# Gated attention with a mixture of experts, one core: the program written out by chunk, a new opening and end, and filler transposes on TensorE

## Chip, core and metric

One core of a Trainium2 chip runs the kernel. The metric is the device time of one execution in microseconds (us). The kernel before took 265.57 us (median of 3 runs, 264.99 to 266.82).

## What is computed

The input x holds 32 x 128 tokens of 128 features. Each of the 128 positions has an index into 32 context matrices. Attention here is one 128x128 product per position; then come a shared expert and 15 routed ones, of which each token keeps three.

```python
# x: (32, 128, 128)   ctx: (32, 128, 128)   layer_idx: (128,)
w = weight[layer_idx]
xattn = jnp.einsum('bsd,sod->bso', x, w)
...
shared = jax.nn.relu(xt @ sW1 + sb1) @ sW2 + sb2
probs = jax.nn.softmax(xt @ router_W + router_b, axis=-1)
top_p, top_i = jax.lax.top_k(probs, 3)
cw = zeros.at[arange(n)[:, None], top_i].set(top_p)
h = jax.nn.relu(jnp.einsum('nd,edh->neh', xt, eW1) + eb1)
ye = jnp.einsum('neh,ehd->ned', h, eW2) + eb2
routed = jnp.einsum('ned,ne->nd', ye, cw)
...
x = x + jnp.tanh(g_xattn[0]) * xattn(_layernorm(x), itok, ctx)
x = x + jnp.tanh(g_ffn[0]) * ffn(_layernorm(x))
```

All is fp32. Each big product is made from three matmuls in a reduced fp32 format: an operand is split into a rounded high part and the rest (hi and lo), and hi x hi, hi x lo and lo x hi are summed.

## The kernel before

The 4096 tokens are worked in 8 chunks of 512 (16 positions of 32 batch rows). An order of instructions for each engine is written out by hand; the engines meet at semaphores. A chunk goes through two preparations and then the experts.

Preparation A of a chunk: layer norm statistics of x (VectorE `stats1`, `means1`, GpSimd `rsqrt1`, VectorE `shifts1`), normalization (ScalarE `norm1`), transposes (TensorE `transpose_xn`, ScalarE `copy_xnT`), the product with the context matrix of each position (`cross`; SyncE, called SP, has gathered the 16 matrices of the chunk with `gather`), the addition (`add_cross`), statistics and normalization again (`stats2_of`, `rsqrt`, `shifts2`, `norm2`).

Preparation B: transposes (`transpose_xn2`), split into x2_hi and x2_lo (`hi_x2`, `lo_x2`), the router's product, softmax, choice of three and gates (`shift_logits`, `exps`, `probabilities`, `top_three`, `gates`), gates transposed (`transpose_gates`, `copy_gates`) and spread over all partitions by way of DRAM (SP: `write_gates`, `spread_gates`, in four groups of experts). In the first chunk the gates of six experts are spread on TensorE instead (`spread_directly`, `copy_spread`).

The experts' loop has 16 steps u. In step u TensorE makes `first(c, u)` (three matmuls into one of four z banks) and `second` of the expert of five steps before (three matmuls summed into `y_bank`); in between VectorE makes t from z (`scale`), ScalarE t_hi, and GpSimd or, for four experts of 16, VectorE t_lo (`low`). Eight t slots rotate. Behind step 4 the sum of the chunk before is closed with an offset product (`finish_y`), ScalarE copies it (`copy_y`), TensorE transposes it (`transpose_y`) and VectorE adds it to x (`add_y`); SP stores it (`store`). During the experts of chunk c, preparation B of chunk c+1 and A of chunk c+2 run, each piece at the step that the dictionaries A_USUAL, B_USUAL, A_FIRST and B_FIRST name. Statistics of x are made for all late chunks during chunk 0. Chunks 1 to 4 run as a hardware loop of two bodies, executed twice.

Ahead of the experts there is an opening: the 32 context matrices are transposed, weights are split, and chunks 0 and 1 are prepared. For chunk 0 the context product is `cross_first`, which reads the matrices in place. Every first product waits behind the gates of chunk 0.

## Time and profile before

| | before |
|---|---|
| runs, us | 264.99, 265.57, 266.82 |
| profiled execution, span in us | 264.0 |
| mean granted TensorE clock | 0.954 |
| TensorE busy | 237.7 us (90%) |
| VectorE busy | 198.2 us (75%) |
| ScalarE busy | 135.6 us (51%) |
| GpSimd busy | 150.5 us (57%) |
| chain that ended last | TensorE 59%, VectorE 14%, GpSimd 7% |

The profile is of one execution. Its times start at the first instruction. PE is TensorE (PEld its weight loads), DVE VectorE, ACT ScalarE, POOL GpSimd, SP the engine that issues most DMAs; a q behind a name is the engine's sequencer. L441 is line 441 of the kernel. TensorE's matmuls overlap: what one costs in a row of them is the distance of their starts, not the duration shown. "PEclk" is the granted share of the full clock of 2.4 GHz, with 0.5 standing for 1.2 GHz.

### The profile page before, as it was taken

The page shows a single profiled execution, that of the slowest core. Times are in us where ns is not written, and L with a number is a line of the kernel's source. Part 1 is how long each engine was busy: PE and PEld are TensorE (multiplying, and loading weights), DVE is VectorE, ACT ScalarE, POOL GpSimd, SP SyncE. Part 2 cuts the span into 40 slices and gives each one's busy share as a digit, 9 for nine tenths or more (in the row PEclk, how much of TensorE's full clock was granted, in tenths as well). Part 3 has the DMA queues.
Part 4 walks back from the last instruction along what each step waited for, and adds up shares of the span by engine and source line. Part 5 has one row for each costly group of instructions (what it writes and reads, how often), then busy time and mean ns, then how long its engine had stood idle before and what let it go on. Part 6 is the DMA issues. An engine that isn't in the chain of part 4 may idle for free.

```text
span 264.0 us, 5117 instructions
## 1 busy us (share of the span) xinstructions
PE 237.7 (90%) x1297; PEld 191.5 (73%) x1297; DVE 198.2 (75%) x556; ACT 135.6 (51%) x259; POOL 150.5 (57%) x128
## 2 busy tenths in 40 slices
PE   0886559897999999999999999999999989999992
PEld 0786547665877888788878887888888868887881
DVE  4356885999996988698859976997698868766641
ACT  1454407834565377537752775277537544444430
POOL 5106332656765468546853685369547855675760
PEclk9998555997999999999999999999999999999999
DMA  6999923930993069706960696059406911770101
GB/s 169 240 273 227 212 81 95 322 108 13 344 312 94 12 188 351 258 12 192 363 235 9 175 369 245 8 171 367 176 15 206 357 66 44 260 338 2 41 1 40
DMA packets 32423, 46.14 MB, mean 175 GB/s; under 512 B 3833, under 2 KB 26394, under 8 KB 29458
## 3 DMA queue, kind: packets, MB, share of 16 engines
q1 hardware_dynamic: 32016, 45.77, 55.2%
q10 hardware_dynamic: 386, 0.13, 0.3%
q8 instruction: 8, 0.13, 0.2%
q14 instruction: 13, 0.11, 0.1%
HBM read 36.21 MB, written 2.34 MB: 146 GB/s over the span
## 4 chain that ended last, share of the span: by engine, by line
PE 59%; DVE 14%; POOL 7%; issue 7%; SPq 5%; ACT 4%; DMA 2%; ACTq 0%; DVEq 0%; POOLq 0%
PE y_bank L441 9%; PE z L441 9%; PE y_bank L442 9%; PE y_bank L443 8%; PE z L443 8%; PE z L442 8%; POOL t_lo L426 6%; DVE t_all L989 2%; PE att_bank L470 2%; ACT xn L686 2%; SPq L317 2%; DVE bn L842 2%; DMA x_sb<-in_x 2%; DVE shift L858 1%; PE flip_bank L495 1%
## 5 line engine op out<-in xcount | busy, mean ns | idle before, releaser
L426 POOL TENSOR_TENSOR t_lo<-t_all,t_hi 128x512 fp32r<-128x512 f32 x96 | 125.6, 1316 | 76.4 <-ACT t_hi L755 67.4
L755 ACT ACTIVATE t_hi<-t_all 128x512 fp32r<-128x512 f32 x128 | 79.4, 628 | 91.7 <-DVE t_all L989 81.9
L989 DVE SCALAR_TENSOR_TENSOR t_all<-z,neg_b1T,gates_all 128x512 f32<-128x512 f32 x120 | 87.6, 745 | 26.1 <-PE z L443 22.5
L441 PE MATMUL z<-x_hi,w_hi 128*128 128x512 f32 x128 | 54.9, 429 | 0.0
L441 PE MATMUL y_bank<-t_hi,w_hi 128*128 128x512 f32 x128 | 51.8, 404 | 1.3 <-ACT y_sb L731 1.3
L443 PE MATMUL z<-x_hi,w_lo 128*128 128x512 f32 x128 | 51.5, 402 | 0.0
L442 PE MATMUL y_bank<-t_lo,w_hi 128*128 128x512 f32 x128 | 51.1, 399 | 0.0
L442 PE MATMUL z<-x_lo,w_hi 128*128 128x512 f32 x128 | 51.0, 399 | 0.0
L443 PE MATMUL y_bank<-t_hi,w_lo 128*128 128x512 f32 x128 | 50.8, 397 | 0.0
L998 DVE TENSOR_TENSOR t_lo<-t_all,t_hi 128x512 fp32r<-128x512 f32 x32 | 25.7, 802 | 7.1 <-ACT t_hi L755 6.9
L390 POOL TENSOR_TENSOR rstd<-var_eps,minus_half 128x4 f32<-128x4 f32 x16 | 17.1, 1066 | 24.4 <-DVE var_eps L853 14.5
L441 PEld LDWEIGHTS y_bank<-t_hi,w_hi 128*128 128x128 f32 x128 | 24.1, 188 | 8.7 <-ACT y_sb L731 2.1
L686 ACT ACTIVATE xn<-x_sb,shift,rstd 128x128 f32<-128x128 f32 (+1 forms) x64 | 27.4, 483 | 4.7 <-DVE shift L858 4.7
L443 PEld LDWEIGHTS z<-x_hi,w_lo 128*128 128x128 f32 x128 | 24.6, 192 | 6.1
L441 PEld LDWEIGHTS z<-x_hi,w_hi 128*128 128x128 f32 x128 | 24.7, 193 | 5.6 <-issue 1.0
L443 PEld LDWEIGHTS y_bank<-t_hi,w_lo 128*128 128x128 f32 x128 | 24.3, 190 | 5.9
L442 PEld LDWEIGHTS y_bank<-t_lo,w_hi 128*128 128x128 f32 x128 | 24.4, 190 | 5.5
L442 PEld LDWEIGHTS z<-x_lo,w_hi 128*128 128x128 f32 x128 | 24.8, 194 | 4.2
L591 PE MATMUL z<-ident,gates_all 128*128 128x128 f32 x32 | 7.0, 398 | 7.7 <-DMA gates_all<-in_ctx 7.7
L591 PEld LDWEIGHTS z<-ident,gates_all 128*128 128x128 f32 x32 | 6.0, 212 | 8.3 <-issue 6.6
L961 DVE SCALAR_TENSOR_TENSOR out_sb<-small_bank,scales,x_sb 128x512 f32<-128x512 f32 x8 | 5.9, 741 | 5.1 <-PE small_bank L582 5.0
L511 PE MATMUL small_bank<-router_parts,x_hi 128*128 128x32 f32 x32 | 7.6, 263 | 2.3 <-ACT x_hi L708 1.5
(102 smaller groups left out, 243.1 us busy)
## 6 DMA issues: line engine op xcount, KB each, us to landing
gates_all<-gates_scratch SPq DMA_DIRECT2D x15, 1024.0 KB, 7.3
gates_all<-gates_scratch SPq DMA_DIRECT2D x8, 1280.0 KB, 7.4
ctx_of_pos<-ctxT SPq DMA_DIRECT2D x112, 64.0 KB, 4.9
gates_all<-gates_scratch SPq DMA_DIRECT2D x7, 512.0 KB, 4.3
gates_all<-in_ctx SPq DMA_DIRECT2D x4, 512.0 KB, 8.1
out_dram<-out_sb SPq DMA_DIRECT2D x32, 64.0 KB, 1.7
x_sb<-in_x SPq DMA_DIRECT2D x4, 384.0 KB, 9.2
gates_all<-in_L_ffn_eW SPq DMA_DIRECT2D x1, 960.0 KB, 6.4
```

Source lines behind the costliest of these rows:

```text
L390: pool.tensor_tensor(rstd, veps, minus_half[:, 0:veps.shape[-1]], ALU.pow).then_inc(rsd, 1)
L426: pool.tensor_tensor(t_lo[n][:, :], t[n], t_hi[n][:, :].bitcast(F32), ALU.subtract).then_inc(t_lo_made_pool, 1)
L441: nc.tensor.matmul(ps_out, wh, xh, start=start, stop=False)
L442: nc.tensor.matmul(ps_out, wh, xl, start=False, stop=False)
L443: return nc.tensor.matmul(ps_out, wl, xh, start=False, stop=stop)
L511: nc.tensor.matmul(small_bank[:, i * 2 * NE:(i + 1) * 2 * NE], x2_hi[p][:, sl], router_parts[:, :, :].rearrange("p h e -> p (h e)"), start ...
L591: mm = nc.tensor.transpose(z[m % Z_BANKS][:, i * P:(i + 1) * P], ctx_raw[:, m * TILES + i, :], ident[:, :])
L686: last = nc.scalar.activation(dst[:, i, :], x_sb[:, at, :].rearrange("p a d -> p (a d)"), ACT.Identity, bias=nmr[:, own], scale=rstd[:, own])
L755: nc.scalar.activation(t_hi[n][:, :], t[n], ACT.Copy).then_inc(t_hi_made, 1)
L961: nc.vector.scalar_tensor_tensor(out_sb[p][:, :, :].rearrange("p i d -> p (i d)"), small_bank[:, :], scales[:, 1:2], x_of(c), ALU.mult, AL ...
L989: nc.vector.scalar_tensor_tensor(t[n], z[u % Z_BANKS][:, :], neg_b1T[:, u:u + 1], gates_all[:, u - 1, :], ALU.max, ALU.mult).then_inc(t_re ...
L998: nc.vector.tensor_tensor(t_lo[n][:, :], t[n], t_hi[n][:, :].bitcast(F32), ALU.subtract).then_inc(t_lo_made_dve, 1)
```

## The change

Loops and their register arithmetic are gone: all eight chunks are written out, each with a plan of its own (chunks 0, 1 and 2 have special ones). The opening is another: the context comes in contiguous rows of 4 KB (its transposed copies are written in strides for it), weights come and are split in smaller pieces, chunk 0 is prepared in two halves and normalized on VectorE, its first five first products and one second product stand ahead of or beside its gates, and the six directly spread gates go through one bank. Statistics of x are made two chunks ahead. GpSimd adds the epsilon and makes t_lo of all experts (in the last chunk three are VectorE's). In the usual plan xn's transposes move from step 3 to 4, the cross product from 4 to 6, its addition from 5 to 8, and the transposes and addition of y from 6 and 7 to 10 and 11. The last chunk's output is copied, transposed, added and stored in halves. `keep_awake(n, bank)` transposes the identity n times into a bank that nobody reads: 14 times ahead of the context transposes, 4 times behind each of their eight banks, and 10, 20 and 4 times around the transposes of chunk 0's two halves. In the diff below a long part of TensorE's program is shown without its removed lines.

```diff
-    A_USUAL = dict(norm1=0, transpose1=3, copy1=3, cross=4, add=5, stats2=7, rsqrt2=9, shift2=10, norm2=10)
...
+
+
+    AB_1 = dict(add=1, stats2=2, rsqrt2=2, shift2=4, norm2=4, transpose2=6, hi=6, lo=7, router=8, logits=8, exps=8,
+                choose=9, transpose3=13, copy3=12)
+    A_2 = dict(stats1=5, means1=6, rsqrt1=7, shift1=8, norm1=8, transpose1=10, copy1=10, cross=12, add=13, stats2=14)
+    AB_2 = dict(rsqrt2=0, shift2=1, norm2=1, transpose2=4, hi=4, lo=5, router=6, logits=6, exps=6, choose=7,
+                transpose3=11, copy3=10)
+    A_3 = dict(stats1=2, means1=3, rsqrt1=4, shift1=5, norm1=5, transpose1=7, copy1=7, cross=9, add=10, stats2=11,
+               rsqrt2=13, shift2=14, norm2=14)
+    B_3 = dict(transpose2=1, hi=1, lo=2, router=4, logits=4, exps=4, choose=5, transpose3=9, copy3=8)
+    LATE = dict(stats1=13, means1=14, rsqrt1=15)
+    A_USUAL = dict(shift1=0, norm1=0, transpose1=4, copy1=4, cross=6, add=8, stats2=9, rsqrt2=11, shift2=12, norm2=12)
     B_USUAL = dict(transpose2=0, hi=0, lo=1, router=3, logits=4, exps=4, choose=5, transpose3=9, copy3=8)
-
-    A_FIRST = dict(norm1=2, transpose1=5, copy1=5, cross=6, add=7, stats2=8, rsqrt2=10, shift2=11, norm2=11)
-    B_FIRST = dict(shift2=0, transpose2=2, hi=1, lo=2, router=4, logits=4, exps=4, choose=5, transpose3=9, copy3=8)
-
-    Y_COPY, Y_TRANSPOSE, Y_ADD = LAG - 1, 6, 7
-
-    def plan(c, left=NCHUNK):
-
-        A, B = (A_FIRST, B_FIRST) if c[1] == 0 else (A_USUAL, B_USUAL)
-        return [(after(c), B)] * (left > 1) + [(after(after(c)), A)] * (left > 2)
+    Y_COPY, Y_TRANSPOSE, Y_ADD = LAG - 1, 10, 11
+
+    def plan(c):
+        if c == 0:
+            return [(1, AB_1), (2, A_2)]
+        if c == 1:
+            return [(2, AB_2), (3, A_3), (4, LATE)]
+        return [(c + 1, B_3 if c == 2 else B_USUAL)] * (c + 1 < NCHUNK) + [(c + 2, A_USUAL)] * (c + 2 < NCHUNK) +\
+            [(c + 3, LATE)] * (c + 3 < NCHUNK)
...
+    def dve_lo(c):
+        return [11, 13, 15] if c == LAST else []
...
+    W1_LO_DVE = [(0, 4)]
+    W1_LO_POOL = [(4, 6), (6, 8), (8, 10), (10, 12), (12, 14), (14, 16)]
+    W2_LO_POOL = [(0, 2), (2, 4), (4, 6), (6, 8)]
...
+            load_x(sp, 0)
             for n in range(CTX_LOADS):
-                sp.dma_start(ctx_raw[:, n * per:(n + 1) * per, :],
-                             ctx_w[n * per:(n + 1) * per].rearrange("m o d -> o m d")).then_inc(ctx_loaded[n], 16)
+                rows = ctx_w.rearrange("m o d -> (m o) d")[n * ROWS * P:(n + 1) * ROWS * P, :]
+                sp.dma_start(ctx_raw[:, n, :, :].rearrange("p j d -> p (j d)"),
+                             rows.rearrange("(p j) d -> p (j d)", j=ROWS)).then_inc(ctx_loaded[n], 16)
+            load_x(sp, 1)
+            sp.dma_start(w1_raw[:, 0, :], sW1).then_inc(w1_loaded[0], 16)
+            sp.dma_start(w1_raw[:, 1:8, :], eW1[0:7].rearrange("e d h -> d e h")).then_inc(w1_loaded[0], 16)
             sp.dma_start(b1rows[0:E, :], eb1).then_inc(biases_loaded, 16)
...
+            gather(1)
+            load_x(sp, 3)
+            write_gates(0)
+
+            sp.wait_ge(w1_lo_dve, len(W1_LO_DVE))
+            sp.wait_ge(w1_lo_pool, len(W1_LO_POOL))
+            sp.wait_ge(ctx_transposed, CTX_BANKS)
+            spread_gates(0, range(DIRECT, len(GROUP)))
+            gather(2)
+            for c in range(4, NCHUNK):
+                load_x(sp, c)
+            for c in range(NCHUNK):
+                if c + 3 < NCHUNK:
+                    gather(c + 3, range(0, POS // 2))
+                if c > 0:
+                    store(c - 1)
+                if c + 1 < NCHUNK:
+                    write_gates(c + 1)
+                    spread_gates(c + 1, range(0, len(GROUP) - 1))
+                if c + 3 < NCHUNK:
+                    gather(c + 3, range(POS // 2, POS))
+                if c + 1 < NCHUNK:
+                    spread_gates(c + 1, range(len(GROUP) - 1, len(GROUP)))
...
-            def rsqrt(veps, rstd, ve, rsd, turn):
-
-                pool.wait_ge(ve, turn)
-                pool.tensor_tensor(rstd, veps, minus_half[:, 0:veps.shape[-1]], ALU.pow).then_inc(rsd, 1)
...
+            def rsqrt1(c):
+                pool.wait_ge(ln1_mean_var, c + 1)
+                if c > 2:
+                    pool.wait_ge(ln1_done, 2 * (c - 2))
+                elif c > 0:
+                    pool.wait_ge(xn_early, c)
+                pool.tensor_scalar(var_eps1[:, :], mean_var1[:, :, 1], EPS, None, ALU.add).then_inc(ln1_var_eps, 1)
+                pool.wait_ge(ln1_var_eps, c + 1)
...
+            def first_of_all():
+
+                pe.wait_ge(first_hi, 2)
+                pe.wait_ge(w1_hi_made, 1)
+                nc.tensor.matmul(z[0][:, :], w1_hi[:, 0, :], x2_hi[0][:, :], start=True, stop=False)
+                router(0)
+                nc.tensor.matmul(z[0][:, :], w1_hi[:, 0, :], x2_lo[0][:, :], start=False, stop=False)
+                pe.wait_ge(w1_lo_dve, 1)
+                nc.tensor.matmul(z[0][:, :], w1_lo[:, 0, :], x2_hi[0][:, :], start=False, stop=True)\
+                  .then_inc(z_done, 1)
...
             def spread_directly(e):
 
                 if e == 0:
                     pe.wait_ge(selector_made, 1)
                     pe.wait_ge(gatesT_parts_copied, 1)
-                if e == 1:
-                    pe.wait_ge(x1_ready, 2)
-                if e >= 2:
-                    pe.wait_ge(direct_gate_copied, e - 1)
-                nc.tensor.matmul(direct_bank[e % 2][:, :], selector[:, e:e + 1].to_broadcast([PARTS_ROWS, P]),
+                else:
+                    pe.wait_ge(direct_gate_copied, e)
+                nc.tensor.matmul(flip_bank[:, :], selector[:, e:e + 1].to_broadcast([PARTS_ROWS, P]),
                                  gatesT_parts[0][:, :], start=True, stop=True).then_inc(gate_spread_direct, 1)
 
...
+            def keep_awake(n, bank):
+
+                for _ in range(n):
+                    nc.tensor.transpose(bank[:, 0:P], ident[:, :], ident[:, :])
 
             pe.wait_ge(ident_made, 2)
+            keep_awake(8, y_bank)
             pe.wait_ge(idx_ready, 1)
             at = nc.values_load_multi_w_load_instructions(
                 idx[0:1, 0:POS], engines=(pe.engine,), min_val=0, max_val=NMAT - 1,
                 skip_runtime_bounds_check_because="brought into range on the chip")[1]
+            keep_awake(6, y_bank)
+            for m in range(CTX_BANKS):
+                transpose_ctx(m)
+                keep_awake(4, y_bank)
+                if m == 3:
+                    transpose_xn(0)
+            cross_first(0)
+            pe.wait_ge(biases_loaded, 64)
+            nc.tensor.transpose(BIAS_BANK[:, 0:NE], b1rows[:, :], ident[0:NE, 0:NE])
+            nc.tensor.transpose(BIAS_BANK[:, NE:2 * NE], b2rows[:, :], ident[0:NE, 0:NE])\
+              .then_inc(biases_transposed, 1)
+            cross_first(1)
+            transpose_xn(1)
+            keep_awake(10, z[1])
+            transpose_first(0)
+            keep_awake(20, z[1])
+            transpose_first(1)
+            keep_awake(4, z[1])
+            first_of_all()
+            for u in range(1, 5):
+                first(0, u)
+            offsets()
+            transpose_gates(0)
+            second(0, 0)
+            spread_directly(0)
+            cross(1)
+            spread_directly(1)
+
+            for c in range(NCHUNK):
                 for u in range(NE):
+                    if c > 0 or u > 4:
+                        first(c, u)
+                    if c == 0 and u == 5:
+                        transpose_offsets()
+                    if c == 0 and 1 <= u <= 4:
+                        spread_directly(u + 1)
+                    if u >= LAG and (c > 0 or u > LAG):
                         second(c, u - LAG)
+                    elif c > 0 and u < LAG:
+                        second(c - 1, NE + u - LAG)
...
+            for u in range(NE - LAG, NE - 1):
+                second(LAST, u)
+            finish_y(LAST)
+            second(LAST, NE - 1, last=True)
+            transpose_y_last(0)
+            transpose_y_last(1)
...
+            act.wait_ge(y_done, LAST + 1)
+            act.wait_ge(y_transposed, LAST)
+            for half in range(2):
+                own = slice(half * HALF, half * HALF + HALF)
+                nc.scalar.activation(y_sb[:, own], y_bank[:, own], ACT.Copy).then_inc(y_copied, 1)
+            act.wait_ge(out_ready, LAST + 2)
...
+            def norm_first(half):
+                two = (2 * half, 2 * half + 1)
+                dve.wait_ge(first_rstd, half + 1)
+                for i in two:
+                    last = nc.vector.tensor_scalar(xn2[:, i, :], x_sb[:, i, :], mean_var2[:, i, 0:1],
+                                                   rstd2[:, i:i + 1], ALU.subtract, ALU.mult)
+                last.then_inc(first_normed, 1)
...
+            norm1_early(1)
+            add_first(0)
+            stats_first(0)
+            add_first(1)
+            norm_first(0)
+            stats_first(1)
+            lo_first(0)
+            norm_first(1)
+            lo_first(1)
             lo_w1(0)
-            shifts1(1)
-            dve.wait_ge(scales_ready, 1)
-            dve.wait_ge(ln1_done, 2)
-            add_cross((0, 0))
-            dve.wait_ge(x1_ready, 1)
-            stats2_of((0, 0), 0)
-            stats2_of((0, 0), 2)
-            aggregate2((0, 0), 2)
-            shifts2((0, 0))
-            lo_w1(1)
```

The first place is TensorE's opening. Before, from the context transposes (L591) and cross_first (L483) to the first z product (L441):

```order
L591 MATMUL z<-ident,gates_all 128x128 x24
L453 MATMUL flip_bank<-ident,xn 128x128 x4
L591 MATMUL z<-ident,gates_all 128x128 x8
L603 MATMUL small_bank<-ident,b1rows 128x16
L604 MATMUL small_bank<-ident,b2rows 128x16
L607 TENSOR_LOAD idx
```

Now the start of the same engine's program, with the fillers at L615 and the context transposes at L416; the pair of L416 and L615 comes eight times:

```order
L615 MATMUL y_bank<-ident 128x128 x8
L620 TENSOR_LOAD idx
L615 MATMUL y_bank<-ident 128x128 x6
L416 MATMUL z<-ident,gates_all 128x128 x4
L615 MATMUL y_bank<-ident 128x128 x4
```

Fillers now stand ahead of and between the transposes, and the loading of the indices ahead of both. Later on, around the preparation of chunk 0 (L470 its transposes, L541 the first z product, L499 and L501 the router):

```order
L432 MATMUL z<-ident,xn 128x128 x4
L615 MATMUL z<-ident 128x128 x10
L470 MATMUL flip_bank<-ident,xn 128x128 x2
L615 MATMUL z<-ident 128x128 x20
L470 MATMUL y_bank<-ident,xn 128x128 x2
L615 MATMUL z<-ident 128x128 x4
L541 MATMUL z<-x_hi,w_hi 128x512
L499 MATMUL small_bank<-router_parts,x_hi 128x32
```

The first z product now stands ahead of the router and the gates. The third place is TensorE around the offset product (L574) in the middle of a chunk, before, where L470 is the cross product and L441 to L443 with y_bank are second(c, 0):

```order
L574 MATMUL y_bank<-gatesT_parts,off_rows 128x512
L458 REGISTER_ALU
L470 MATMUL att_bank<-ctx_of_pos,xnT 32x128 x16
L538 REGISTER_ALU
L441 MATMUL z<-x_hi,w_hi 128x512
L442 MATMUL z<-x_lo,w_hi 128x512
L443 MATMUL z<-x_hi,w_lo 128x512
L553 REGISTER_ALU
L441 MATMUL y_bank<-t_hi,w_hi 128x512
```

and now (L577 the offset product, L432 xn's transposes, L559 second(c, 0)):

```order
L577 MATMUL y_bank<-gatesT_parts,off_rows 128x512
L432 MATMUL flip_bank<-ident,xn 128x128 x4
L533 MATMUL z<-x_hi,w_hi 128x512
L534 MATMUL z<-x_lo,w_hi 128x512
L535 MATMUL z<-x_hi,w_lo 128x512
L559 MATMUL y_bank<-t_hi,w_hi 128x512
```

Between offset product and second(c, 0) the cross product has gone and four transposes have come. On ScalarE the same place reads before (L700 copies xnT, L731 copies y):

```order
L700 ACTIVATE xnT<-flip_bank 128x512
L752 REGISTER_ALU
L755 ACTIVATE t_hi<-t_all 128x512
L712 ACTIVATE exps_sb<-logits 128x60
L728 REGISTER_ALU
L731 ACTIVATE y_sb<-y_bank 128x512
```

and now (L719 copies xnT, L762 copies y):

```order
L777 ACTIVATE t_hi<-t_all 128x512 x3
L736 ACTIVATE exps_sb<-logits 128x60
L719 ACTIVATE xnT<-flip_bank 128x512
L762 ACTIVATE y_sb<-y_bank 128x512
L777 ACTIVATE t_hi<-t_all 128x512 x4
```

The copy of xnT has moved from ahead of a t_hi to right ahead of the copy of y.

## Rows read from the trace of the kernel before

**Rows 1.** Busy time by chunk: stretch, length, then each engine's busy time (instructions), granted clock.

```profile
39.59:71.60 32.01, 28.69 (x142) 21.74 (x140) 28.34 (x112) 18.55 (x38) 18.00 (x16) 0.86 0.53 170
71.60:98.94 27.34, 27.02 (x155) 21.34 (x153) 23.23 (x61) 15.67 (x31) 16.64 (x14) 1.00 0.51 160
98.94:125.43 26.49, 26.49 (x154) 21.36 (x153) 21.60 (x57) 15.57 (x32) 16.99 (x14) 1.00 0.62 204
...
204.88:230.79 25.91, 25.03 (x118) 20.21 (x117) 19.96 (x48) 12.92 (x23) 17.30 (x14) 1.00 0.51 178
230.79:254.44 23.65, 23.27 (x103) 18.53 (x101) 15.07 (x22) 10.59 (x17) 15.54 (x13) 1.00 0.28 109
```

**Rows 2.** TensorE's timeline of the opening: start, length, instruction, count, idle before.

```profile
9.65 3.79 PE L591 MATMUL z<-ident,gates_all 128*128 128x128 f32 x16 [1.04 <-DMA gates_all<-in_ctx]
...
14.08 1.28 PE L591 MATMUL z<-ident,gates_all 128*128 128x128 f32 x8
...
16.38 3.83 PE L483 MATMUL att_bank<-ctxT,t_all 128*128 x32 [0.79 <-ACT t_all L800]
...
39.59 0.77 PE L441 MATMUL z<-x_hi,w_hi 128*128 128x512 f32 x1
```

**Rows 3.** VectorE's timeline: var_eps of chunk 2, and the last operation of the first gates.

```profile
32.27 2.35 DVE L853 TENSOR_SCALAR var_eps<-mean_var 128x4 f32<-128x4 f32 x1
...
38.56 0.22 DVE L951 TENSOR_TENSOR gates_tok<-gates_tok 128x60 fp32r<-128x60 f32 x1
```

**Rows 4.** TensorE by microseconds: stretch, length, busy, granted clock, DMA share, GB/s.

```profile
24.00:25.00 1.00, 1.00 (x10) 0.91 1.03 209
...
45.00:46.00 1.00, 1.00 (x8) 0.85 0.36 103
...
62.00:63.00 1.00, 1.00 (x5) 0.68 0.02 8
...
65.00:66.00 1.00, 1.00 (x4) 0.61 0.25 45
```

**Rows 5.** Timeline around the offset product in chunk 3: TensorE, then ScalarE.

```profile
134.15 0.39 PE L574 MATMUL y_bank<-gatesT_parts,off_rows 80*128 80x512 f32 x1
134.47 1.08 PE L470 MATMUL att_bank<-ctx_of_pos,xnT 128*32 128x128 f32 x32
135.48 0.50 PE L441 MATMUL z<-x_hi,w_hi 128*128 128x512 f32 x1
...
136.37 0.50 PE L441 MATMUL y_bank<-t_hi,w_hi 128*128 128x512 f32 x1
...
135.50 0.25 ACT L712 ACTIVATE exps_sb<-logits 128x60 f32<-128x60 f32 x1 [0.17 <-DVE logits L910]
135.66 0.58 ACT L731 ACTIVATE y_sb<-y_bank 128x512 f32<-128x512 f32 x1
```

**Rows 6.** TensorE's timeline in chunk 6: second(6, 0).

```profile
215.16 0.50 PE L441 MATMUL y_bank<-t_hi,w_hi 128*128 128x512 f32 x1 [0.88 <-ACT y_sb L731]
```

**Rows 7.** Groups by line: instruction and count, busy us, mean ns of one, idle before.

```profile
L426 POOL TENSOR_TENSOR t_lo<-t_all,t_hi 128x512 fp32r<-128x512 f32 x96 | 125.6, 1316 | 76.4 <-ACT t_hi L755 67.4 <-PE y_bank L443 7.9
L390 POOL TENSOR_TENSOR rstd<-var_eps,minus_half 128x4 f32<-128x4 f32 x16 | 17.1, 1066 | 24.4 <-DVE var_eps L853 14.5 <-DVE var_eps L1009 9.0
...
L882 DVE BATCH_NORM_STATS2 bn<-x_sb 128x6 f32<-128x128 f32 (+1 forms) x32 | 7.5, 282 | 0.1
...
L876 DVE SCALAR_TENSOR_TENSOR x_sb<-att_bank,scales,x_sb 128x512 f32<-128x512 f32 (+1 forms) x8 | 6.0, 749 | 0.3
...
L889 DVE TENSOR_TENSOR x_lo<-flip_bank,x_hi 128x512 fp32r<-128x512 f32 x8 | 5.5, 689 | 4.1 <-ACT x_hi L708 4.1
```

**Rows 8.** SP's timeline, and DMA issues by line with median landing time.

```profile
47.33 5.52 SPq L273 DMA_DIRECT2D ctx_of_pos<-ctxT  x8
...
gates_all<-gates_scratch SPq DMA_DIRECT2D x7, 512.0 KB, 4.3
```

**Rows 9.** Timeline of the end: the last product, and the last addition.

```profile
257.94 0.39 PE L574 MATMUL y_bank<-gatesT_parts,off_rows 80*128 80x512 f32 x1
...
259.70 0.75 DVE L961 SCALAR_TENSOR_TENSOR out_sb<-small_bank,scales,x_sb 128x512 f32<-128x512 f32 x1 [5.01 <-PE small_bank L582]
```

1176 lines of the change are left out of this document (576 added, 600 removed).

## Prediction

> **What bounds the kernel now.** First the busy time by chunk, each stretch running from the start of one chunk's first z product to the next one's [rows 1]. In chunk 2 (98.94 to 125.43) TensorE is busy for 26.49 of 26.49 us, VectorE for 21.60, GpSimd for 16.99, ScalarE for 15.57: the period is TensorE's alone. The matmul starts in [rows 5] lie 0.233 us apart, so a step (one expert's first and one expert's second product, six matmuls) is 1.4 us and sixteen are 22.4; the other 4.1 us are transposes, router, attention and offset product. Chunk 6, where no attention is left to prepare, takes 25.91, chunk 7 23.65. Chunk 0 takes 32.01 us though it holds only 11 second products, and its granted clock is 0.86 of full. Next the TensorE timeline of the opening [rows 2]: the first z product starts at 39.59. So TensorE can be given time in the first 71.6 us only; after that every microsecond that it is made to wait is added to the span of 264.0.
>
> Two things stretch the opening. VectorE is on the chain of waits: its var_eps on 128x4 takes 2.35 us to 34.6, and from there logits to gates end at 38.8 [rows 3], with every z product queued behind them. And the clock [rows 4]: it falls to 0.50 in the microsecond from 24, comes back in the one from 45, and falls again in the one from 62.
>
> **The change, part by part.** All times are on the trace of before.
>
> *Context.* TensorE now makes 14 fillers and waits for the indices before the first context transposes, then puts 4 fillers behind each bank's 4. At 1.2 GHz 16 transposes take 3.79 us, 0.22 each; among the 8 at 14.08, which take 1.28, the spacing halves to 0.11 [rows 2]: 2.4 GHz, after 5 us without a pause. With indices and register loads done near 5.2 TensorE is busy without a pause from there, so I put the rise at 10.2. Six fillers and two banks of eight run slow until then, six banks at 0.9 us and the 4 transposes of xn end at 16, and cross_first starts at 16.6 behind the last copy, against 16.38 now. Nothing is won, and the 4 KB rows in which the context now comes only feed fillers. Cross_first keeps its 3.83 us, plus the biases: 20.7. Not to be seen in the trace: the ctxT copies now write in strides (0 to +1.2 us; I take 0, since four banks rotate and only the last copy is on the path), and VectorE awaits the router weights between two of them (0 to +2; I take 0).
>
> *To the first z.* VectorE: four statistics and aggregates 1.3 us from 16.6, GpSimd's add and rstd 1.3, four normalizations 0.7 (unseen on VectorE; a 128x128 statistic is 0.28, so 0.7 to 1.1): 19.9. By halves, from [rows 7]: add 0.4, statistics 0.7, rstd 1.3, norm 0.4, transposes 0.35, x2_hi 0.35, x2_lo 0.4. The first half is normed at 22.7, the second's rstd is there at 24.6, its norm at 25.0, the 20 fillers end at 25.3, its transposes 25.6, x2_hi 26.0, x2_lo 26.4; the router ends at 27.4. Unknown: GpSimd's small add on var_eps, between 0 and the 1.07 us of the rstd on the same tile; I take 0.2, as it needs no power, and two lie on this chain (up to +1.7). The bursts of fillers delay real work by 0.3 us.
>
> *To the gates.* From 34.6 to 38.8 in before, 4.2 us [rows 3]; one scale of 0.75 us goes in between, so 27.5 becomes 32.3: 6.5 us earlier. Five z products lie beside it (until 31), then the offset products and the gates' transposes, 33.2.
>
> *Into the loop.* z(0,5) stands behind the fifth direct spread, and all spreads now share one bank, each behind the last copy. A 128x512 copy is 0.58 us [rows 5], with a t_hi between 1.1. First copy done 35.3, second 36.5, a w2 copy of twice that size to 37.5, fifth 40.8, z(0,5) at 41.1. Before it TensorE idles four to five microseconds among the experts, where no filler stands. [Rows 4] say what follows a pause: the clock fell at 62.4 and was back by 65.8. I count it low until 46, which costs 2.3 us.
>
> *The rest of chunk 0.* 11 first and 10 second products are 14.7 us, the extras without offset product and y transposes 3.5; 41.1 + 18.2 + 2.3 puts chunk 1 at **61.6, against 71.6: -10.0 us**. Beside it VectorE has 11 scales (7.5 us), the gates' chain (4.2), statistics, add and x2_lo (4) from 42.4, and GpSimd 14 subtractions and a rstd from 41.8 to 61.5, needed five steps later. Both just hide.
>
> *SP's queue there.* Gather(2), 16 transfers at 0.65 (eight in 5.52 us, [rows 8]), sixteen x loads and half of gather(3) now stand ahead of write_gates(1): issued at 60.6, its data ready at 59.6. The first spread, 4.3 us from issue to landing [rows 8], lands near 66.5 and is wanted at 64.4 by VectorE. Behind it wait the scales, and TensorE for them only at z(1,5), 70.7: hidden.
>
> *The y copy, in every chunk.* This is a loss. second(c,0) overwrites y_bank and waits for the y copy, with one first product between it and the offset product. In before [rows 5] the cross product of 1.0 us filled the time: offset product 134.15, cross 134.47, z(3,5) 135.48, second(3,0) 136.37; the y copy runs from 135.66 to 136.24. The cross now comes two steps later. In its place stand 0.4 us of xn's transposes, and on ScalarE the xnT copy (0.53 from start to start) comes between exps and the y copy. TensorE would be ready at 135.6; exps starts at 135.50 as now, the xnT copy at 135.66, the y copy 136.2 to 136.8, second(3,0) at 136.9. That is 1.3 us of idle instead of 0.1, in each of chunks 2 to 5. Chunk 6, without cross, shows the pattern already: 0.88 us idle, ended by the y copy [rows 6]; it stays. In chunk 1 an x2_hi copy stands ahead of it, 0.6 more than now. **+1.2 x 4 + 0.6 = +5.4 us.**
>
> *GpSimd takes all subtractions.* 16 x 1.316, two rstd at 1.066 [rows 7] and two adds are 23.6 us of a 27.7 us chunk, 25.3 with the adds at their upper bound: hidden. VectorE is rid of four subtractions and two var_eps, worth nothing in a chunk that TensorE sets. Loops written out: 26.49 is all busy, so 0. The y add at step 11 holds SP's stores, and behind them write_gates, until 1.2 us before the chunk's end; the first spread lands at 3.1 of the next, wanted at 2.9, with five microseconds of z banks as cover: 0.
>
> *Tail.* From the last product at 257.94 the y copy and transposes bring the add to 259.70 [rows 9]; by halves the last add ends 0.5 us sooner, the stores stay. **-0.5.**
>
> **Sum.** 264.0 - 10.0 + 5.4 - 0.5 = 258.9 us of span. The runs' median 265.57 is 1.6 above the profiled span: **260.5**.
>
> **A rule weighed.** First the rows: up to the rise at 14.6 TensorE had done transposes alone [rows 2]. The Trainium skill, "TensorE: Matmul & The Clock Gate", Part 4 on transposes, says that these do not count as TensorE's activity the way matmuls do. By the rule the fillers would buy nothing and the sum is the fifth case below; by the rows it is 260.5.
>
> **The rivals.**
> - *The y copy stays hidden*, as when a later second product shifts TensorE against ScalarE. For it: [rows 5] leave 0.1 us of wait now, so small shifts count. Against: both engines' orders are fixed. 260.5 - 5.4 = 255.1; 17%.
> - *The opening gives half.* Late data, slow strided copies, VectorE's normalizations held up as var_eps is in [rows 3], or a longer low clock. Chunk 1 at 66: 265; 20%.
> - *Slower: GpSimd becomes the bound.* Its subtractions would have to take longer once VectorE runs beside all of them. A chunk is GpSimd's from (27.7 - 2.4) / 16 = 1.58 us each, and the kernel is over 1% slower from 1.66; at 1.7 a chunk is 29.6, six times 1.9 more: 272. Against: the mean of 96 is 1.316 with VectorE 80% busy [rows 1, 7]. 6%.
> - *Fillers do nothing for the clock.* The banks end at 21, cross_first takes 7.6, chunk 1 starts 8.5 us later: 269. Against: [rows 2]. 4%.
>
> **How the numbers follow.** My forecast has 53%, with its own range of 257 to 264 (opening +-2.5, y copy 0.9 to 1.5 a chunk). For 8 in 10 the range takes in the hidden y copy and the half opening: 254.0 to 265.8. Faster by over 1%, about what a measurement tells from no change, is under 262.9: most of the forecast's share and all of the second case, 0.68. Within 1%: the forecast's upper end and most of the third case, 0.23. Slower: 0.09.
>
> **What would show it.** Right if in the profile of the changed kernel the first z product starts near 26, TensorE pauses between single spreads from 36 to 41 with the granted clock at 0.5 behind it, chunk 1 starts near 61.6, and chunks 2 to 5 take 27.7 us with 1.3 us idle before second(c,0), ended by the y copy, while GpSimd is busy for 23 to 24 of them and is waited for by nobody. Wrong if chunk 1 starts before 59 or after 65, if those chunks take 26.5, or if t_lo or a spread's landing ends TensorE's waits. If the clock stays up after 16 us, 2.3 us more are won.

## The result

The changed kernel takes 279.25 us (median of 4 runs, 278.82 to 279.53) beside 266.07 us for the kernel before on the same chip: a ratio of 1.048 (95% interval 1.043 to 1.052), 13 us **slower**. Forecast were 260.5 us. The profiled execution's span is 277.5 us against 264.0. Two executions of the experiments below, at 282.89 and 282.77 us, were in the chip's slower state and are left out of the ratios, though not of the medians.

Busy time by chunk in the changed kernel (stretch, length, busy us of PE, PEld, DVE, ACT, POOL with instruction counts, granted clock, DMA share, GB/s), to be laid beside [rows 1]:

```profile
29.21:72.89 43.68, 37.73 (x217) 28.45 (x217) 30.11 (x101) 22.11 (x40) 25.75 (x26) 0.80 0.45 132
72.89:103.03 30.14, 27.05 (x155) 21.18 (x153) 22.30 (x71) 15.67 (x30) 23.05 (x22) 1.00 0.54 179
103.03:132.50 29.47, 26.84 (x155) 21.28 (x154) 22.13 (x62) 15.99 (x32) 23.24 (x22) 1.00 0.54 179
132.50:161.15 28.65, 26.92 (x154) 21.24 (x153) 21.38 (x62) 15.43 (x31) 22.89 (x21) 1.00 0.57 186
...
218.46:244.39 25.93, 25.05 (x118) 20.21 (x117) 16.21 (x43) 13.27 (x24) 21.86 (x18) 1.00 0.45 165
244.39:268.05 23.66, 23.30 (x103) 18.55 (x102) 13.78 (x20) 10.61 (x17) 17.98 (x15) 1.00 0.46 176
```

The first z product starts at 29.21 instead of 39.59, ten microseconds early, and yet chunk 1 starts at 72.89 instead of 71.60. From there chunk 1 takes 30.14 us (27.34 before), chunks 2 to 5 take 115.4 together (105.9), chunks 6 and 7 what they took. 1.3 + 2.8 + 9.5 is the whole difference of 13.5 us in span, but for 0.1 won at the end. Two stretches have to be explained: the opening, and the steady chunks.

**A steady chunk.** The timeline of the changed kernel in steps 0 to 5 of chunk 3 (start, length, engine, line, operation, count, idle before and what ended it):

```profile
132.36 2.61 POOL L383 TENSOR_TENSOR t_lo<-t_all,t_hi 128x512 fp32r<-128x512 f32 x2 [0.27 <-ACT t_hi L777]
...
134.93 0.23 POOL L345 TENSOR_SCALAR var_eps<-mean_var 128x4 f32<-128x4 f32 x1
...
135.25 1.04 POOL L347 TENSOR_TENSOR rstd<-var_eps,minus_half 128x4 f32<-128x4 f32 x1
...
136.26 2.56 POOL L383 TENSOR_TENSOR t_lo<-t_all,t_hi 128x512 fp32r<-128x512 f32 x2
136.32 1.26 DVE L875 SCALAR_TENSOR_TENSOR shift<-mean_var,rstd 128x4 f32<-128x4 f32 x1 [1.80 <-POOL rstd L347]
...
139.09 5.06 POOL L383 TENSOR_TENSOR t_lo<-t_all,t_hi 128x512 fp32r<-128x512 f32 x4 [0.28 <-ACT t_hi L777]
...
141.31 0.39 PE L577 MATMUL y_bank<-gatesT_parts,off_rows 80*128 80x512 f32 x1
...
141.71 0.22 DVE L974 TENSOR_TENSOR logits<-logits,small_bank 128x60 f32<-128x60 f32 x1
...
142.21 0.79 DVE L979 TENSOR_TENSOR logits<-logits,logit_max 128x60 f32<-128x60 f32 x1
...
143.04 0.25 ACT L736 ACTIVATE exps_sb<-logits 128x60 f32<-128x60 f32 x1 [0.82 <-DVE logits L979]
143.20 0.58 ACT L719 ACTIVATE xnT<-flip_bank 128x512 f32<-128x512 f32 x1
...
143.67 0.59 ACT L762 ACTIVATE y_sb<-y_bank 128x512 f32<-128x512 f32 x1
...
144.32 0.50 PE L559 MATMUL y_bank<-t_hi,w_hi 128*128 128x512 f32 x1 [1.48 <-ACT y_sb L762]
```

The y copy could have started when the offset product ended, at 141.70. It starts at 143.67, behind the exponentials, which wait for logits, and behind the xnT copy. The operation that they wait for, L979 on 128x60, takes 0.79 us; in before the same one took 0.23 (mean of 8), and so did its neighbour L974 here. At the chunk's start shift, on 128x4, takes 1.26 us, with 1.80 us of idle VectorE ahead of it. Both end within 0.1 us of the end of a GpSimd subtraction: shift at 137.58, behind the first of the two that start at 136.26, and L979 at 143.00, behind the third of the four that start at 139.09. The idle time ahead of shift is GpSimd's queue: var_eps and rstd stand behind two subtractions. The groups of the changed kernel (count, busy us, mean ns, idle before):

```profile
L383 POOL TENSOR_TENSOR t_lo<-t_all,t_hi 128x512 fp32r<-128x512 f32 x125 | 160.1, 1296 | 55.0 <-ACT t_hi L777 53.0
...
L875 DVE SCALAR_TENSOR_TENSOR shift<-mean_var,rstd 128x4 f32<-128x4 f32 x6 | 7.5, 1256 | 6.8 <-POOL rstd L347 6.8
L951 DVE SCALAR_TENSOR_TENSOR shift<-mean_var,rstd 128x4 f32<-128x4 f32 x7 | 8.4, 1196 | 5.5 <-POOL rstd L364 5.5
```

**The opening.** TensorE, from the last of the five early z products to z(0,5), which is first(0, 5), the first one behind the spreads; this stretch from the gates to z(0,5) is the hand-over below:

```profile
33.87 4.30 PE L602 MATMUL small_bank<-biasT,w_raw 128*128 128x1 f32 x32
38.03 1.08 PE L513 MATMUL flip_bank<-ident,gates_tok 128*112 128x128 f32 x4
...
40.50 0.76 PE L571 MATMUL flip_bank<-gatesT_parts,selector 80*128 80x512 f32 x1
...
46.50 0.80 PE L571 MATMUL flip_bank<-gatesT_parts,selector 80*128 80x512 f32 x1 [1.16 <-ACT gates_all L769]
47.98 0.79 PE L571 MATMUL flip_bank<-gatesT_parts,selector 80*128 80x512 f32 x1 [0.69 <-ACT gates_all L769]
...
50.05 0.63 PE L533 MATMUL z<-x_hi,w_hi 128*128 128x512 f32 x1
```

and what stands on VectorE and GpSimd ahead of it:

```profile
26.81 1.44 DVE L917 TENSOR_SCALAR xn<-x_sb,mean_var,rstd 128x128 f32<-128x128 f32 x2 [0.45 <-POOL rstd L354]
...
34.52 0.67 DVE L1011 TENSOR_TENSOR gates_tok<-probs,struck 128x60 f32<-128x60 f32 x1
35.23 1.31 DVE L1015 CAST gates_tok<-gates_tok 128x60 fp32r<-128x60 f32 x2
36.57 0.69 DVE L1018 TENSOR_TENSOR gates_tok<-gates_tok 128x60 fp32r<-128x60 f32 x1
```

```profile
26.75 1.42 POOL L369 TENSOR_TENSOR w_lo<-gates_all,w_hi 128x256 fp32r<-128x256 f32 x2
...
34.38 2.79 POOL L369 TENSOR_TENSOR w_lo<-gates_all,w_hi 128x256 fp32r<-128x256 f32 x4
```

The gates are done at 37.25, only 1.5 us before those of before. The last four operations of their chain (L1011 to L1018), which meet GpSimd's w_lo, take 2.67 us together; the same four take 0.73 in the kernel before. Then z(0,5) waits for six spreads, one after the other over one bank. In before these lay between z products; here it starts at 50.05, when before has it at 49.58. The granted clock in the changed kernel:

```profile
12.70:36.60 23.90, 21.92 (x173) 19.98 (x171) 15.57 (x60) 7.46 (x16) 10.84 (x17) 1.00 0.64 155
36.60:53.70 17.10, 13.77 (x64) 9.01 (x63) 10.37 (x30) 9.90 (x18) 6.94 (x7) 0.50 0.61 190
```

### The profile page after: what moved, and what is told of

Same layout as the page of the kernel before. It is cut to its first block, busy times and chain, and to the rows that moved or that the text cites. A ratio compares the mean times of both kernels' runs of the same rounds, so it can differ in the third digit from the quotient of the medians.

```text
span 277.5 us, 4817 instructions
## 1 busy us (share of the span) xinstructions
PE 248.0 (89%) x1377; PEld 197.4 (71%) x1377; DVE 184.9 (67%) x526; ACT 132.2 (48%) x250; POOL 190.6 (69%) x183
## 4 chain that ended last, share of the span: by engine, by line
PE 68%; POOL 10%; issue 8%; DVE 7%; ACT 3%; DMA 2%; SPq 1%; DVEq 0%; POOLq 0%; ACTq 0%
PE y_bank L559 9%; PE z L533 9%; PE y_bank L560 9%; PE y_bank L561 9%; PE z L535 9%; PE z L534 8%; POOL t_lo L383 8%; PE att_bank L460 2%; DMA gates_all<-in_ctx 2%; PE z L416 2%; PE small_bank L602 1%; PE y_bank L615 1%; ACT y_sb L762 1%; DVE logits L979 1%; PE small_bank L499 1%
## 5 line engine op out<-in xcount | busy, mean ns | idle before, releaser
L383 POOL TENSOR_TENSOR t_lo<-t_all,t_hi 128x512 fp32r<-128x512 f32 x125 | 160.1, 1296 | 55.0 <-ACT t_hi L777 53.0
L1049 DVE SCALAR_TENSOR_TENSOR t_all<-z,neg_b1T,gates_all 128x512 f32<-128x512 f32 x120 | 88.7, 744 | 50.0 <-PE z L535 33.6
L559 PE MATMUL y_bank<-t_hi,w_hi 128*128 128x512 f32 x128 | 52.0, 406 | 8.2 <-ACT y_sb L762 8.2
L533 PE MATMUL z<-x_hi,w_hi 128*128 128x512 f32 x127 | 54.3, 428 | 0.0
L535 PE MATMUL z<-x_hi,w_lo 128*128 128x512 f32 x127 | 50.5, 398 | 0.0
L534 PE MATMUL z<-x_lo,w_hi 128*128 128x512 f32 x127 | 50.2, 395 | 0.0
L559 PEld LDWEIGHTS y_bank<-t_hi,w_hi 128*128 128x128 f32 x128 | 24.3, 190 | 16.4 <-ACT y_sb L762 11.2
L710 ACT ACTIVATE xn<-x_sb,shift,rstd 128x128 f32<-128x128 f32 x28 | 12.2, 483 | 9.1 <-DVE shift L951 9.0
L698 ACT ACTIVATE xn<-x_sb,shift,rstd 128x128 f32<-128x128 f32 x24 | 10.5, 484 | 9.4 <-DVE shift L875 9.4
L615 PE MATMUL y_bank<-ident 128*128 128x128 f32 x46 | 9.4, 350 | 3.5 <-issue 2.0
L875 DVE SCALAR_TENSOR_TENSOR shift<-mean_var,rstd 128x4 f32<-128x4 f32 x6 | 7.5, 1256 | 6.8 <-POOL rstd L347 6.8
L951 DVE SCALAR_TENSOR_TENSOR shift<-mean_var,rstd 128x4 f32<-128x4 f32 x7 | 8.4, 1196 | 5.5 <-POOL rstd L364 5.5
L345 POOL TENSOR_SCALAR var_eps<-mean_var 128x4 f32<-128x4 f32 x8 | 1.8, 231 | 14.0 <-DVE mean_var L870 14.0
L615 PEld LDWEIGHTS y_bank<-ident 128*128 128x128 f32 x46 | 7.6, 187 | 3.8 <-issue 2.3
```

The source lines that it names most:

```text
L383: pool.tensor_tensor(t_lo[n][:, :], t[n], t_hi[n][:, :].bitcast(F32), ALU.subtract).then_inc(t_lo_made_pool, 1)
L533: nc.tensor.matmul(zu, w1_hi[:, u, :], x2_hi[p][:, :], start=True, stop=False)
L534: nc.tensor.matmul(zu, w1_hi[:, u, :], x2_lo[p][:, :], start=False, stop=False)
L535: nc.tensor.matmul(zu, w1_lo[:, u, :], x2_hi[p][:, :], start=False, stop=True).then_inc(z_done, 1)
L559: nc.tensor.matmul(y_bank[:, :], w2_hi[:, u, :], t_hi[n][:, :], start=u == 0, stop=False)
L615: nc.tensor.transpose(bank[:, 0:P], ident[:, :], ident[:, :])
```

## Experiments on the steady chunks

Ratios are to the kernel before on the same chip; the changed kernel's is 1.048 [1.043, 1.052]. All edits but those in the section on the kernel before are made to the changed kernel.

**The cross product back in its place.**

```diff
-    A_USUAL = dict(shift1=0, norm1=0, transpose1=4, copy1=4, cross=6, ...)
+    A_USUAL = dict(shift1=0, norm1=0, transpose1=3, copy1=3, cross=4, ...)
```

> In chunks 2 to 5 the transposes and the copy of xn go back to step 3 and the cross product to step 4, between the offset product and second(c,0); all else is as in the changed kernel. Theory A (the cross product was the cover of the y copy): the 1.48 us of idle time ahead of second(c,0) fall to 0.1 in each of the four chunks, each takes 27.2 us or less instead of 28.65, and the time falls by 5.5 to 8.5 us, to 271 to 274. Theory B (GpSimd, which now has every subtraction, is late and the wait only shows at the y copy): the idle time moves to another product, the chunks keep more than 28.2 us, and the time stays within 2 us of 279.

Measured: 279.01 us, ratio 1.046 [1.041, 1.051]; chunks 3 to 5 take 29.0, 28.05 and 28.1 us. The wait ahead of second(c,0) is gone, but nothing is won: the cross product itself now waits.

```profile
143.21 1.08 PE L460 MATMUL att_bank<-ctx_of_pos,xnT 128*32 128x128 f32 x32 [1.74 <-issue]
```

```profile
132.80 5.79 SPq L240 DMA_DIRECT2D ctx_of_pos<-ctxT  x8
```

These are the last eight of its context transfers. The last of them lands at 143.1, and the product starts at 143.21. They are issued from 30.2 us after the start of chunk 2 on (23.7 in before), because they stand behind the store, and the store behind the y addition, now in step 11. Neither theory had this; the later cross product hid it.

**The y copy ahead of exponentials and xnT copy.** On ScalarE `copy_y` moves from the end of step 4 to right behind `hi_t(c, 4)`.

> ScalarE copies y ahead of the exponentials and of the copy of xn in step 4; TensorE's order is that of the changed kernel. If both halves of my account of the wait are right (no cross product in between, and one copy of 0.55 us ahead of the y copy), the 1.48 us of idle time fall to 0.9 in chunks 2 to 5, what chunk 6 shows, and the time falls by 2 to 2.5 us. If the order on ScalarE costs nothing and only the missing cross product does, the wait stays at 1.48 us and the time at 279.

Measured: 270.19 us, 1.013 [1.008, 1.017]: 9 us won by moving one instruction. In the profiled execution chunks 1 to 5 give 7.6 us of this and chunk 6 another 0.5; the rest is an opening that came earlier there, which the edit does not touch.

```profile
127.32:154.44 27.12, 26.86 (x154) 21.26 (x153) 21.42 (x62) 15.52 (x31) 22.92 (x21) 1.00 0.61 197
```

The whole wait of 1.48 us goes in chunks 2 to 5, not 0.6 of it. So the missing cross product was not needed as a cover: what made the copy late was the queue in front of it on ScalarE. In chunks 1 and 2 other waits stay, 0.61, 0.72 and 1.13 us, for the normalizations behind shift.

**Four subtractions per chunk back on VectorE.**

```diff
-        return [11, 13, 15] if c == LAST else []
+        return [11, 13, 15] if c == LAST else [1, 5, 9, 13]
```

> VectorE makes t_lo of experts 1, 5, 9 and 13 in chunks 0 to 6, as before the change; GpSimd the other twelve. Theory E (GpSimd's queue delays the power for rstd, and with it xn and its transposes): the idle times of 1.7 and 1.5 us ahead of the transposes of xn in chunks 0 and 1 fall under 0.5, and the time falls by 2 to 5 us. My prediction's account (nobody waits for GpSimd): no change over 1 us. If VectorE becomes the one that is late (in before it was busy 80 per cent of a chunk), the y wait is unchanged and new waits for t or x2_lo appear, and the time grows.

Measured: 279.16 us, 1.044 [1.037, 1.050], which the interval doesn't tell from the changed kernel. The profiled execution is the one of 282.89 us, so its trace is not read, and theory E's waits are not tested. A quarter of the work moved back to VectorE is no remedy; it loads VectorE by as many subtractions.

**GpSimd's subtractions cut to 32 columns** from chunk 1 on.

> From chunk 1 on GpSimd computes only 32 of the 512 columns of each t_lo (the rest keeps old values, so the output is not the reference's); TensorE, VectorE and ScalarE have all their work. Theory F (GpSimd's back-to-back subtractions of 1.3 us are the root: a small VectorE operation does not end before the subtraction that is running, and rstd stands behind two of them): shift falls from 1.2 us to 0.25, the subtraction of the maximum from the logits from 0.58 to 0.22, the y wait from 1.48 us under 0.7, the chunks 2 to 5 take 26.5 to 27.5 us, and the time falls by 6 to 10 us. Theory G (the wait is TensorE's and ScalarE's order alone, as I predicted): 1.3 to 1.5 us of idle time ahead of second(c,0) stay, the chunks keep at least 28.2 us, and the time falls by less than 3 us.

Measured: 271.37 us, 1.020 [1.015, 1.025]. Groups and a chunk of this run:

```profile
L952 DVE SCALAR_TENSOR_TENSOR shift<-mean_var,rstd 128x4 f32<-128x4 f32 x7 | 2.2, 308 | 0.0
L876 DVE SCALAR_TENSOR_TENSOR shift<-mean_var,rstd 128x4 f32<-128x4 f32 x6 | 2.0, 339 | 0.0
```

```profile
128.90:156.50 27.60, 26.67 (x154) 21.33 (x153) 19.01 (x62) 15.73 (x30) 6.48 (x21) 1.00 0.58 191
```

The two means still hold one shift each from chunk 0, of 1.27 and 1.24 us, where the subtractions are whole; behind it every shift takes 0.15 us. The chunk falls from 28.65 to 27.6. A wait of 0.93 us ahead of second(c,0) stays: that is the part that the order makes without GpSimd's long subtractions. Chunks 1 to 5 take 139.6 us together, against 145.6 in the changed kernel and 133.3 in before: 6.0 us are GpSimd's, 6.3 the order's. Theory F holds for about half of the loss, G for the other half.

**Both remedies.**

> The two remedies together: GpSimd computes 32 of the 512 columns of each t_lo from chunk 1 on (the output is not the reference's), and ScalarE copies y ahead of the exponentials. If the loss of 2.16 us per chunk has two parts, the order around the y copy (1.1, left over in the run with short subtractions) and GpSimd's occupancy (1.05), chunks 3 to 5 take 26.5 us as before the change, and the time is 264 to 267. If there is a third part, they stay at 27.1, what the early y copy alone gives.

Measured: 267.66 us, 1.002 [0.998, 1.005].

```profile
127.57:154.19 26.62, 26.62 (x155) 21.34 (x154) 19.05 (x62) 15.63 (x30) 6.49 (x21) 1.00 0.57 200
```

No idle time is left, and the chunk is the 26.5 us of before to within 0.15: the loss of 2.16 us has no third part of any size. The two are not independent, though: the early copy alone takes off 1.55, GpSimd's occupancy another 0.5; the other way round it is 1.05 and 1.0, since part of what GpSimd delays is what stood in front of the copy.

**Rstd and shift of the first norm a few steps earlier**, and the same with the early y copy.

```diff
-    LATE = dict(stats1=13, means1=14, rsqrt1=15)
-    A_USUAL = dict(shift1=0, norm1=0, ...)
+    LATE = dict(stats1=10, means1=11, rsqrt1=12, shift1=14)
+    A_USUAL = dict(norm1=0, ...)
```

> For chunks 4 to 7 the statistics, rstd and shift of the first norm are made in steps 10 to 14 instead of 13 to 16, so that the chunk no longer begins with rstd on GpSimd and a shift of 1.25 us on VectorE behind it. Theory F1 (this chain at the chunk's start makes the scales, the logits and so the y copy late): the y wait in chunks 2 to 5 falls from 1.48 us to 0.7 or less and the time by 3 to 6 us. Theory F2 (only the logits' operation held up in step 4 counts, and what stands behind it on ScalarE): the y wait stays within 0.3 us of 1.48, and the time within 1.5 us of 279.

> The changed kernel, with the y copy ahead of the exponentials and, for chunks 5 to 7, rstd and shift of the first norm in the chunk before (steps 12 and 14). If the chain rstd, shift at a chunk's start is what GpSimd's occupancy costs, chunks 3 to 5 go from 27.1 to 26.5 or 26.7 us, and the time is 268 to 270. If they stay at 27.1, the rest of GpSimd's part lies elsewhere (the second norm's shift, the logits).

Measured: alone 278.88 us, 1.044 [1.039, 1.049]. Chunks 3 to 5 fall from 28.65 to 27.9, the y wait from 1.48 to 1.24: by the wait and the time F2 holds (within 0.3 us of 1.48, within 1.5 us of 279), though these chunks are 0.75 us shorter. Chunk 2 grows to 33.4 at the same time, with a wait of 2.30 us for the second normalization, and the clock falls twice there; that the earlier statistics are what pushes it back is an inference. With the y copy early, and only for chunks 5 to 7, the run takes 269.88 us, 1.013 [1.008, 1.018]; chunks 3 to 5 take 27.05, 26.98 and 26.61. Against 27.1 that is 0.1 in chunks 3 and 4, which still make rstd and shift for a later chunk, only in other steps, and 0.5 in chunk 5, which makes none any more. So it is not the place of this chain at the chunk's start that costs the half microsecond, as I had it, but having it among GpSimd's subtractions at all.

**All of it back: cross product, y copy, y addition.**

```diff
-    Y_COPY, Y_TRANSPOSE, Y_ADD = LAG - 1, 10, 11
+    Y_COPY, Y_TRANSPOSE, Y_ADD = LAG - 1, 6, 7
```

> The cross product back at step 4 (transposes and copy of xn at 3), the y copy ahead of the exponentials, and the transposes and the sum of y back at steps 6 and 7, so that the store and the context transfers behind it on the DMA queue start some 5 us earlier in each chunk. If the cross product in the run with step 4 alone waited (0.75 to 1.74 us) for its context, this wait is gone and with the y copy early no idle time over 0.3 us is left in chunks 3 to 5: 26.5 to 27.0 us each, and a time of 267 to 269. If the wait of the cross product was for ScalarE's copy of xn or the like, it stays at 0.7 us or more, the chunks take 27.2 us or more and the time is over 270.

Measured: 272.78 us, 1.025 [1.019, 1.032]. The cross product waits no more, which fits the late transfers, but chunks 3 to 5 take 27.9 us: the router now waits 0.69 and the gates' transposes 0.29. The forecast of 26.5 to 27.0 failed; what holds up the router there was not taken apart. So within the changed kernel the new order with the early copy (1.013) is better than these three places restored. The old kernel with GpSimd's new load, further down, is better than both.

## Experiments on the opening

One caution for all readings here. Many of these runs have the changed kernel's own program up to the first z product, and still it starts anywhere between 27.39 and 29.40, by and large the sooner the earlier the clock rises (9.8 to 13.1 us). The changed kernel's profiled execution, with 29.21, is a late one. So places behind it are also given as distances from the first z product. Where nothing in the opening was edited, chunk 1 starts 42.8 to 43.7 us behind it (43.68 in the changed kernel).

**No fillers.** `keep_awake` makes none.

> All transposes of the identity are left out (nobody reads them). Theory C (they hold the clock up): the granted clock rises later than 12.7 us and falls before the experts, the first z product starts 3 to 8 us later than 29.2, and the time is 3 to 8 us longer than 279. Theory D (they do nothing for the clock): the granted clock follows the same course as with them, and the time is 279, or up to 1.5 us less where they stood in the way of a transpose.

Measured: 281.12 us, 1.054 [1.050, 1.058]. Granted clock by stretch in this run:

```profile
25.00:31.90 6.90, 6.09 (x19) 4.84 (x20) 4.31 (x17) 2.45 (x5) 3.15 (x6) 0.51 0.31 88
31.90:38.70 6.80, 6.40 (x47) 5.61 (x45) 3.77 (x16) 1.75 (x3) 3.90 (x5) 1.00 0.21 58
38.70:52.40 13.70, 10.20 (x48) 6.08 (x49) 9.93 (x29) 8.91 (x17) 6.58 (x6) 0.50 0.76 237
```

So they do hold the clock (without them it is down from 25.0 to 31.9), but they also stand in the way: the first z product starts at 26.50 here, ahead of every run with fillers, and chunk 1 at 71.38, which is within what unedited openings give (70.7 to 72.9). So the gain is spent before chunk 1. What this run loses in all comes later, 1.4 us in chunk 2, where the clock falls once, and 1.2 in chunk 7; the program is the same there, so no cause is shown, and its interval meets the changed kernel's. Neither theory: the clock follows C, the opening D.

**Offset products later.** Four pieces behind spreads 2 to 5.

> The 16 offset products (4.3 us on TensorE) leave their place ahead of the gates' transposes and stand in four pieces behind the spreads 2 to 5, where TensorE waits 0.7 us each time. Theory H (they stand in the path of the gates): z(0,5) starts 1.0 to 2.5 us earlier than at 50.05, and as they also were where the clock fell, the fall comes with the pause for the gates or later; the time falls by 1 to 4 us. Rival: the pieces (1.07 us each) are longer than the pauses and the copies were the pace, so z(0,5) comes within 0.5 us of 50.05 and the time is within 1 us of 279.

Measured: 281.89 us, 1.062 [1.058, 1.065]. TensorE idles 3.24 us from 34.2 until the gates come, and transposes them at 37.5 instead of 38.0. At their old place they held up the gates' transposes by only 0.55 us; behind the spreads, at the half clock, the pieces (1.70 us each) are longer than the pauses (0.69), and z(0,5) starts at 52.6. The rival stands, and by more than it said.

**The clock held through the hand-over**, with the offset products in four pieces as above.

```diff
-            offsets()
+            offsets(0)
+            keep_awake(6, small_bank)
+            offsets(1)
+            keep_awake(6, small_bank)
             transpose_gates(0)
             second(0, 0)
             spread_directly(0)
+            keep_awake(6, small_bank)
             cross(1)
...
                         spread_directly(u + 1)
+                        keep_awake(6 if u < 3 else 3, small_bank)
+                        if u > 2:
+                            offsets(u - 1)
```

> The changed kernel, with the pauses of the hand-over from the gates to the experts filled too: half of the offset products with 12 transposes of the identity ahead of the gates' transposes, 6 transposes ahead of the cross product of chunk 1, 6 or 3 behind each later spread, and the other offset products behind spreads 4 and 5. Theory H2 (the clock fell because TensorE did only one-column products and pauses; at 0.5 everything until 53.7 us is slow): no stretch at 0.5 is left between 13 and 54 us, z(0,5) starts at 46 to 48 instead of 50.05, and the time falls by 3 to 6 us. Rival (the clock comes back and falls by its own, or low clock costs nothing since ScalarE's copies set the pace): z(0,5) later than 49 and a time within 1.5 us of 279, or more because of the added work.

Measured: 281.15 us, 1.056 [1.050, 1.062].

```profile
9.80:47.40 37.60, 33.12 (x273) 28.94 (x272) 23.10 (x81) 15.41 (x29) 15.19 (x21) 1.00 0.69 191
47.40:50.80 3.40, 2.81 (x9) 1.70 (x8) 3.37 (x6) 0.54 (x2) 2.81 (x3) 0.50 0.62 176
```

The clock stays up for 37.6 us and z(0,5) starts at 46.95, where H2 has it. But 1.7 of these 3.1 us are an early first z product, at 27.47; from there to z(0,5) it is 19.5 us instead of 20.8. Chunk 1, at 71.45, is 44.0 us behind the first z product, so nothing of it arrives: waits of 0.59 us for the offsets' split and 1.18 for xn2 appear on the way. And the whole is no faster. With nearly the full clock throughout, the time is not better: the clock alone was not what the opening lacked.

**Only two spreads.**

> The direct spreads 2 to 5 and their copies are left out, so experts 3 to 6 of chunk 0 are scaled with old values (the output is not the reference's); all else is as in the changed kernel. Theory L (the row of spread, copy, spread before z(0,5) sets the opening): z(0,5) starts 5 to 6 us earlier than 50.05, and chunk 1 starts 5 us earlier, at 67 to 68. Rival (something behind it would be late anyway: the attention path of chunk 1 on VectorE and GpSimd, or the gathered context): z(0,5) comes earlier, but TensorE's waits between z(0,5) and chunk 1 grow from 2.6 us by 2 us or more, and chunk 1 starts after 69.5.

Measured: 277.54 us, 1.042 [1.037, 1.047]. z(0,5) starts at 40.72, 9.3 us earlier, and chunk 1 at 70.48, 2.4 us earlier. Of both, 1.8 us are an early first z product, at 27.39: from there, z(0,5) comes 7.5 us sooner and chunk 1 0.6, which is within the spread of unedited openings. TensorE, then VectorE in this run:

```profile
46.73 0.43 PE L608 MATMUL small_bank<-ident,off_blocks 128*80 128x128 f32 x1 [4.52 <-DVE off_blocks L1077]
```

```profile
43.93 0.72 DVE L1065 TENSOR_TENSOR w_lo<-w_raw,w_hi 128x256 fp32r<-128x256 f32 x1
44.57 0.47 DVE L935 BATCH_NORM_STATS2 bn<-x_sb 128x6 f32<-128x128 f32 x2
...
45.37 0.72 DVE L1045 SCALAR_TENSOR_TENSOR t_all<-z,neg_b1T,gates_all 128x512 f32<-128x512 f32 x1
...
46.50 0.17 DVE L1077 TENSOR_TENSOR off_blocks<-off_whole_T,off_blocks 128x16 fp32r<-128x16 f32 x1
```

The spreads do set z(0,5), but VectorE's queue stands right behind them: scales, w2_lo, chunk 1's statistics, the offsets' split, and TensorE waits 4.52 us for the last. More goes to further waits (0.79, 1.01 and 0.89 us) and to the low clock, down until 54.16: from z(0,5) to chunk 1 TensorE is busy 22.55 us, where I had 18.2 at the full clock. The rival (something behind it is late anyway) is right.

**All of GpSimd's long operations short**, in the opening too.

> GpSimd computes 32 of 512 columns of every t_lo, in chunk 0 too, and 8 of 128 columns of its shares of w1_lo and w2_lo (cleared to zero beforehand; the output is not the reference's). The other engines have all their work. Theory K (GpSimd's long operations hold up VectorE's small ones in the opening: second norm 1.44 us, gates chain 6.5 us instead of 4.9, rstd behind subtractions later): the first z product starts 1 us earlier than 29.2, the gates are done 2.5 to 3.5 us earlier than 37.25, z(0,5) 3 us earlier than 50.05, chunk 1 starts at 67 to 69, and the time is 4 to 6 us under the 271.4 of the run with short subtractions from chunk 1 on. Rival (the hand-over's chain of copies and the low clock set the opening): chunk 1 starts after 71.

Measured: 271.10 us, 1.016 [1.011, 1.021], the same as with the subtractions alone.

```profile
34.27 0.22 DVE L1017 TENSOR_TENSOR gates_tok<-probs,struck 128x60 f32<-128x60 f32 x1
34.53 0.32 DVE L1021 CAST gates_tok<-gates_tok 128x60 fp32r<-128x60 f32 x2
34.88 0.22 DVE L1024 TENSOR_TENSOR gates_tok<-gates_tok 128x60 fp32r<-128x60 f32 x1
```

The chain from the router's end to the gates takes 4.5 us instead of 6.5, so theory K is right about the operations. But z(0,5) comes only 0.6 us earlier, since the offset products now end last ahead of the gates' transposes, and chunk 1 starts at 71.66, 42.6 us behind the first z product instead of 43.7; the wait for xn behind rstd is 0.62 us there instead of 1.72.

## Experiments on the kernel before

**Fillers alone** (with one filler between every two offset products, 20 ahead of them, 16 around xn2's transposes, 30 ahead of the gates').

> The kernel before, with nothing of the change but transposes of the identity: 20 behind the first cross product, one between every two offset products, 4 and 12 around the transposes of xn2, 30 ahead of the gates' transposes. If transposes alone hold the clock, the stretch at 0.5 from 24.8 to 45.3 us goes, the first z product starts 0.5 to 2 us earlier than 39.59, the spreads and z products behind it take 0.23 us apart instead of 0.43, and the time falls by 3 to 5 us, to 261 to 263. If they don't count, the clock falls at 24.8 as now and the time is 265 to 267.

Measured: 266.13 us, 0.998 [0.994, 1.002]. The clock is at 0.5 from 24.4 to 34.6, up again from 34.6 to 51.7. The first z product starts at 41.12, 1.5 us later, chunk 1 at 71.21, 0.4 earlier, and chunk 1 is 1.5 us longer. The clock comes back early, and nothing is won.

**All subtractions on GpSimd, alone**, and with the early y copy.

```diff
-    DVE_LO = [1, 5, 9, 13]
+    DVE_LO = []
```

> The kernel before, with nothing of the change but GpSimd making all 16 subtractions of a chunk. If GpSimd's occupancy costs by itself (small VectorE operations held up, rstd late), the chunks grow from 26.5 us to 27 or more and the time by 3 to 8 us. My prediction's account (16 subtractions of 1.3 us are hidden in a chunk of 26.5): the time stays within 1 us of that of before. A third way: VectorE, rid of 32 subtractions, gives time back, and the time falls.

> The kernel before, with all subtractions on GpSimd (0.9 per cent faster by itself) and the y copy ahead of the exponentials. The early copy should take away the 0.88 us of idle time ahead of second(6,0) but 0.38, so 0.5 us more, and nothing elsewhere: 263.5 to 264.2 beside a kernel before of 266 to 267, a ratio of 0.989. If it delays the exponentials and with them the gates of the next chunk, the time is that of the kernel with all subtractions on GpSimd or up to 1 us more.

Measured: 264.25 us, 0.991 [0.988, 0.994]; with the early copy 263.37 us, 0.990 [0.986, 0.994]. **Both beat the kernel before, and the changed one by some 15 us.** The intervals do not tell the two apart. Chunks 1 and 2 of the first run, then chunks 1 and 6 of the second:

```profile
71.03:97.59 26.56, 26.56 (x154) 21.35 (x153) 20.93 (x57) 16.46 (x32) 21.97 (x19) 1.00 0.49 162
97.59:123.96 26.37, 26.37 (x154) 21.41 (x153) 18.88 (x54) 15.74 (x30) 21.43 (x18) 1.00 0.64 212
```

```profile
71.00:97.40 26.40, 26.40 (x155) 21.44 (x153) 20.93 (x57) 16.17 (x32) 21.77 (x19) 1.00 0.51 162
...
202.97:228.38 25.41, 25.04 (x118) 20.22 (x117) 16.09 (x43) 12.19 (x21) 21.82 (x19) 1.00 0.48 174
```

GpSimd's load alone is worth 0.8 us in chunk 1 and 0.1 or less in each other up to chunk 5: a gain, where I had nothing. In the old order rstd and shift of the first norm are made in chunk 0 for all chunks from 3 on; in the changed order this chain is in each chunk, and the same load costs about a microsecond a chunk, half of one once the y copy is early. It is also a matter of who meets whom. In the first of these runs the logits' L910 keeps its 0.22 us (at most 0.32 in eight) and the second norm's shift, at 119.16 in chunk 2, takes 0.15, because both start in a pause of GpSimd's. What is held up in most chunks is var_eps, to some 1.15 us, and no product of TensorE's waits for it. How much of the difference is the missing chain and how much the meeting times was not separated, beyond the 0.5 us of chunk 5 above.

## Why the prediction was wrong

- **What bounds the kernel: right.** Lost time in chunks 1 to 5 went one for one into the span.
- **The sum.** Against the forecast span 18.6 us are missing: 11.3 in the opening (+1.3 where I had -10.0), 6.0 for GpSimd's subtractions (where I had 0), 0.9 for the y copy and the order around it (6.3 where I had 5.4), 0.4 in the tail. Either of the first two would have turned the gain into a loss by itself.
- **The y copy: nearly the right size, the mechanism only partly right.** TensorE's waits for it are 1.5 us in each of chunks 2 to 5, where I had 1.3, and 1.04 in chunk 1. That 1.3 and 1.5 lie so close is in part luck: I took the exponentials' start "as now", and it is late by L979's delay; with GpSimd's subtractions short the wait is 0.93. The run with the copy moved shows that its place behind them decides, not the missing cross product, whose cover is worth nothing once the copy is early.
- **"GpSimd takes all subtractions ... hidden": a step that failed.** I compared 23.6 us of work with a chunk of 27.7, and saw only a throughput limit (my rival wanted over 1.58 us per subtraction; it is 1.30). The cost is in latency: the small operations of VectorE's that coincide with a subtraction last until it ends, 1.25 us instead of 0.15 for shift, and rstd queues behind two of them. With the subtractions short it is gone: 6.0 us in chunks 1 to 5. Most of it shows in the later y copy and in waits that I had nowhere, for xn or xn2 in chunks 1 and 2 (0.60, 1.45 and 1.12 us) and for the router in 3 to 5 (0.25 each). [Rows 3] showed it, var_eps at 2.35 us on 128x4, and I read that as a delay that the change removes.
- **"Chunk 1 at 61.6": the other step that failed, by 11.3 us**, in four terms. Router's end 3.3 us late: context at 8.05 instead of 6.6 and the clock's rise at 12.7 instead of 10.2 (1.9), the second norm at 1.44 us (most of the rest). The 1.9 belong to this execution: in two others with the same beginning cross_first starts at 16.7 and 16.8, close to my 16.6, and the first z product at 27.4. Gates 1.65 more: I priced the chain at 4.9 with nobody on the other side of VectorE. Hand-over 12.8 us instead of 8.8: the offset products take 4.3 us, of which some 0.6 reach beyond the gates, the clock falls in them, so that what TensorE does behind it takes nearly twice as long, and spreads come every 1.5 us, not 1.1. Rest of chunk 0 22.8 instead of 20.5: waits of 1.7 us for xn, behind rstd, and 0.9 for the gates' bank.
- **Early z products as a gain: the error in the method.** I moved one chain forward and assumed that the rest would follow. The runs show three or four chains of nearly one length: offset products beside gates (0.6 us apart), spreads, VectorE's queue behind them. Measured from the first z product, taking one away brought chunk 1 forward by 1.1 us at most; leaving out four spreads, 7.5 us of the path, gave 0.6. No run brought the opening near 61.6, so which term would have to go first stays open.
- **Clock: half right.** The fillers hold it, as [rows 2] promised. I put the pause among the spreads as the cause of its fall; it falls at 36.6, while TensorE makes the one-column offset products without a pause. And its price was overrated: held up, it brings 1.4 us as far as z(0,5), and none to the whole.
- **Tail: 0.5 us expected, 0.1 found** (from the last product's start to the end 5.96 us against 6.04).
- **Rivals.** "The opening gives half" was nearest for the opening, and still too kind: the opening gave nothing. The slower case had the right engine and the wrong mechanism, and 6% was too little for an engine going from 17 to 23 us of a 26.5 us chunk.

What stays open: which of VectorE's operations behind the spreads would have to move for the early opening to pay, and why the router waits in the run with all three places restored.

## What to carry to other kernels

An engine that is busy 80% of a period is not hidden because it fits: look at what short operations of its neighbours meet it, and what stands in order behind them. A copy that frees the bank of the bound engine belongs ahead of everything in its step that can wait; here that is 9 us for one moved instruction. Before an opening is rebuilt, take the assumed bound away by leaving its work out, and see how far the end moves: here 7.5 us of the path gave 0.6. And compare stretches from a common point: the same opening began up to 2 us earlier in one execution than in another.

## What the hardware showed

Small VectorE operations that start while a GpSimd subtraction (t_lo or w_lo) runs last until it ends, with the one exception below, if they have both inputs in SBUF (shift on 128x4 1.26 us, 0.15 with short subtractions; L979 0.79 instead of 0.22) or are a cast or a tensor_scalar in SBUF (L1015 1.31 for two, 0.32 with short ones; L917 1.44 for two, 0.60 with short ones). L974, with one input in PSUM, takes 0.22 us at 141.71, in the middle of a subtraction. The Trainium skill, "SBUF — State Buffer", section "Who interferes with whom", draws the line in the same place: a VectorE operation with two SBUF inputs meets a GpSimd one that reads SBUF at a shared pair of ports, as does a copy, cast or tensor_scalar in a mode that uses both; one holds off the other for a whole instruction, and others are spared. The trace agrees for the subtractions. It does not for GpSimd's rstd on 128x4, which runs from 48.85 to 49.89 in the changed kernel: two casts and a subtraction on 128x16 that start from 49.19 to 49.48 beside it take 0.17 or 0.18 us each, as the same three do in before, from 28.94 on, with GpSimd idle.

The other direction occurs once: at 52.44 a w_lo of VectorE's on 128x256 keeps its 0.41 us, and the GpSimd subtraction around it, from 52.34, takes 1.66 us instead of 1.30.

The clock rises behind transposes alone: up to 12.7 us in the changed kernel, and up to 14.6 in before, TensorE has made nothing else. With fillers it then stays at 1.00 until 36.6; without them it is at 0.51 from 25.0 to 31.9. The Trainium skill, "TensorE: Matmul & The Clock Gate", Part 4, says of a 128x128 bf16 transpose that it does not count as TensorE's being busy in the same way as a matmul, and that the full clock does not engage. These fp32 transposes disagree with it, and the measurement decides. During the offset products TensorE was busy without a pause, from 33.87 to 38.17, and the clock fell at 36.6 all the same. What made it fall is not shown.

The sixteen one-column fp32 products are 32 instructions on TensorE, 0.11 us apart at the full clock and 0.21 behind its fall: 4.3 us for 16 columns of output.
